# Attention: the first query product of batches 2 and 3 made in the last steps of the batch ahead

**Profiler page.** One profiled execution on the slowest core, in us unless ns is written; L12 is line 12 of the kernel. 1 busy time (PEld: TensorE's weight loads), 2 busy tenths in 40 slices (PEclk: granted clock), 3 DMA queues, 4 the chain that ended last, 5 costly groups with the idle time before them and its releaser, 6 DMA issues. The chain is left out here.

```text
span 1575.4 us, 18514 instructions
## 1 busy us (share of the span) xinstructions
PE 1402.0 (89%) x5788; PEld 555.9 (35%) x5788; DVE 1279.1 (81%) x1874; ACT 847.2 (54%) x1153; POOL 780.1 (50%) x643
## 2 busy tenths in 40 slices
PE   4899899898899568958998999999998888999998
PEld 1343333343344333323324333233333333343433
DVE  6888988988987797767997996996996797666654
ACT  3676566666544620014783575475476444656554
POOL 2998998998986261234631441350001233343342
PEclk8899999999999779977999999999999999999999
DMA  7454654555675899566414423332302300000000
GB/s 257 123 144 144 152 148 139 154 148 168 162 215 159 224 217 204 140 220 130 85 25 95 91 38 86 81 61 57 77 11 35 84 1 1 27 1 27 1 27 27
DMA packets 155440, 164.81 MB, mean 105 GB/s; under 512 B 95936, under 2 KB 95936, under 8 KB 154576
## 3 DMA queue, kind: packets, MB, share of 16 engines
q1 hardware_dynamic: 123200, 126.82, 30.7%
q0 software_dynamic: 7168, 25.17, 6.9%
q10 hardware_dynamic: 24976, 11.64, 2.8%
HBM read 140.07 MB, written 19.33 MB: 101 GB/s over the span
## 5 line engine op out<-in xcount | busy, mean ns | idle before, releaser
L1680 DVE TENSOR_REDUCE att_mx<-att_ring 128x1 f32<-128x512 f32 x512 | 320.1, 683 | 7.7 <-PE att_ring L1366 6.3
L444 POOL TENSOR_TENSOR ssm_dBu<-ssm_du,ssm_BC 128x1024 f32<-128x1024 f32 x128 | 304.0, 2386 | 20.1 <-DVE ssm_du L480 18.0
L1555 ACT ACTIVATE att_Pr<-att_psT 128x1024 f32<-128x1024 f32 x256 | 248.2, 1022 | 116.9 <-PE att_psT L1386 115.2
L294 PE MATMUL ssm_psY<-ssm_hC,ident 128*128 128x512 f32 x512 | 245.3, 612 | 16.8 <-DVE ssm_hC L500 12.1
L1947 POOL TENSOR_TENSOR mlp_both<-mlp_first,mlp_third 128x512 f32<-128x512 f32 x88 | 126.6, 1439 | 218.4 <-ACT mlp_first L2067 104.2
L394 ACT ACTIVATE ssm_dA<-ssm_delta,ssm_negA 128x512 f32<-128x512 f32 x256 | 165.0, 681 | 122.9 <-DVE ssm_hC L500 121.4
L545 DVE TENSOR_TENSOR_SCAN ssm_dA<-ssm_dA,ssm_dBu 128x512 f32<-128x512 f32 x160 | 191.9, 1217 | 30.4 <-ACT ssm_dA L394 27.9
L2181 DVE SCALAR_TENSOR_TENSOR mlp_first<-mlp_psQ,mlp_s_gu,mlp_first 128x512 f32<-128x512 f32 x176 | 131.6, 748 | 96.8 <-ACT mlp_first L2067 86.4
L2000 PE MATMUL mlp_psD<-mlp_Wd,mlp_hT 128*128 128x512 f32 x352 | 158.3, 594 | 2.9 <-DVE X L2128 2.9
L294 PEld LDWEIGHTS ssm_psY<-ssm_hC,ident 128*128 128x128 f32 x512 | 98.1, 195 | 155.2 <-issue 105.4
L1987 PE MATMUL mlp_psQ<-mlp_xh,late_Vgu 128*128 128x512 f16 x352 | 134.9, 383 | 17.3 <-DVE mlp_first L2181 14.5
(11 more groups left out here) (296 smaller groups left out, 2160.2 us busy)
## 6 DMA issues: line engine op xcount, KB each, us to landing
ssm_BC<-bc_rows SPq DMA_DIRECT2D x128, 512.0 KB, 4.9
moe_W<-in_masksT POOLq DMA_DIRECT2D x32, 512.0 KB, 9.3
late_words<-in_gate_upT SPq DMA_DIRECT2D x32, 176.0 KB, 3.9
X<-in_x SPq DMA_DIRECT2D x4, 1024.0 KB, 10.5
rows<-moe_XP SPq DMA_DIRECT2D x4, 1024.0 KB, 15.9
vals<-ssm_v_out ACTq DMA_DIRECT2D x12, 272.0 KB, 4.4
att_V<-vals SPq DMA_DIRECT2D x3, 1088.0 KB, 5.4
keys<-ssm_zs ACTq DMA_DIRECT2D x12, 256.0 KB, 4.5
```

The lines of the kernel that those rows point to most:

```text
L294: nc.tensor.matmul(psY[:, w, :], ident[:], hC[:, w, g % RC, :], start=False, stop=(n == DS - 1)).then_inc(summed, 1)
L444: nc.gpsimd.tensor_tensor(dBu[:, g % RB], du[:, b % 2, hh * W:(hh + 1) * W, :], BC[:, g % RING, 0, :].unsqueeze(1).broadcast_to([P, W, S]) ...
L1555: nc.scalar.activation(Pr[:, i % NP_], psT[:, i % 2], ACT.Exp).then_inc(exp_done, 1)
L1680: nc.vector.tensor_reduce(mx[:, m % 3, qt, row_order(j)], bank(("score", i)), AX.X, ALU.max, negate=True).then_inc(maxed, 1)
```

**Old kernel.**

- time, median of 3 runs: 1579.45 us (1576.74 to 1581.62)
- the profiled execution: 1577.26 us, span 1575.4 us
- busy: TensorE / VectorE / ScalarE / GpSimd: 1402.0 / 1279.1 / 847.2 / 780.1 us
- first and last query product (all batches): start at 710.6 and 1102.5 us
- row transposes of batch 2, of batch 3: start at 961.07 and 1085.07 us

**Computes.**

```python
x = x + _L1_xattn_ref(_layernorm(x, axis=-1), ctx_1024, pos, pos, Wq, Wkv, Wout, bout)

def _L1_xattn_ref(x, ctx, pos_map, ctx_pos_map, Wq, Wkv, Wout, bout):
    ...
    q = (x @ Wq).reshape(b, n, N_HEADS, HEAD_DIM)
    k, v = jnp.split(ctx @ Wkv, 2, axis=-1)
    ...
    q = apply_axial_rope(q, pos_map)
    k = apply_axial_rope(k, ctx_pos_map)
    logits = jnp.einsum('bqhd,bkhd->bhqk', q, k) * scale
    w = jax.nn.softmax(logits, axis=-1)
    attn = jnp.einsum('bhqk,bkhd->bqhd', w, v)
    return attn.reshape(b, n, N_HEADS * HEAD_DIM) @ Wout + bout
```

**Patch.** For batches 2 and 3 the four row transposes are issued in steps 27 and 28 of the batch ahead, two in each, into banks of the ring; VectorE copies them out instead of ScalarE. The first query product is made in steps 29 to 32, one quarter (two records) in each; in step 33 VectorE rotates it, ScalarE makes its high part and VectorE its low part. In step 33 the rotation stands before the normalising of the last group of results. The opening of batches 2 and 3 then starts with `turn_heads(0)`. The turned rows lie in what was `xo`, and the turned heads in the first half of `Pr`: the two tiles change places, in batches 0 and 1 as well. VectorE normalises the next batch's rows in step 26 and decodes in steps 28 and 30 (before: rows in 26 and 27, decoding in 26 and 30).

```diff
@@ -1061,7 +1061,8 @@
         stats = sb("stats", [P, TILES, 6])
         Pr = sb("Pr", [P, NP_, 2, S])
         Vgu, words, sign, shift, heads, xo, Wout, bout = (late.Vgu, late.words, late.sign, late.shift, late.heads, late.xo, late.Wout, late.bout)
-        xT = Pr[:, 0:2].rearrange("p i w s -> p (i w) s")
+        xT = xo
+        oT = Pr[:, 0:2].rearrange("p i w s -> p (i w) s")
         key_rows, key_sin = xn[:, 0:2], xn[:, 2, :]
         room = Vgu[:].rearrange("p g o -> p (g o)").bitcast(F32)
         returned_to = (Pr[:, 2:4].rearrange("p i w s -> p (i w) s"), room[:, 0:NT * D].rearrange("p (t d) -> p t d", d=D),
@@ -1103,6 +1104,7 @@
         LEAD = 6
         EARLY = STEPS - NT
         KEYS_AT, BIAS_AT = 1, 5
+        ROWS_AT, QUERY_AT = STEPS - 5, STEPS - 3
         BACK_AT = {0: 2, 6: 1}
         ADD_AT = {1: 0, 9: 1, 17: 2, 23: 3}
 
@@ -1123,15 +1125,23 @@
             for s in range(-LEAD, STEPS + NT):
                 yield s, divmod(s, NT), divmod(s + LEAD, NT)
 
+        def early_rows(b):
+
+            return 1 <= b < B - 1
+
         def ring_order(b):
 
-            order = [(b, "proj", k) for k in range(NT if b else 2 * NT)]
+            order = [(b, "proj", k) for k in range(1 if b >= 2 else 0, NT if b else 2 * NT)]
             for s, (g, kt), (m, mk) in steps():
                 for n in range(NT):
                     if m < NG:
                         order.append((b, "score", (m * NT + mk) * NT + n))
                 if kt == 1 and g >= 1:
                     order.append((b, "results", g - 1))
+                if early_rows(b) and s in (ROWS_AT, ROWS_AT + 1):
+                    order.extend((b + 1, "row", 2 * (s - ROWS_AT) + n) for n in range(2))
+                if early_rows(b) and s == QUERY_AT:
+                    order.append((b + 1, "proj", 0))
             return order
 
         order = [item for b in range(B) for item in ring_order(b)]
@@ -1187,7 +1197,7 @@
             a_.sems.extend(p_.sems)
             marks.append(dict(turned=turned, lo_done=lo_done, maxed=maxed, nmT_done=nmT_done, o_done=o_done, av_done=av_done, LAST=LAST,
                               rot_done=rot_done, nm_done=nm_done, o_turned=o_turned, rstd_done=rstd_done, consts=consts,
-                              biased=biased, keys_done=keys_done))
+                              biased=biased, keys_done=keys_done, xT_done=xT_done, proj=proj))
 
             def claim(pe, item):
 
@@ -1200,12 +1210,35 @@
                         pe.wait_ge(marks[of]["maxed"], n + 1)
                     elif kind == "results":
                         pe.wait_ge(marks[of]["o_done"], n + 1)
+                    elif kind == "row":
+                        pe.wait_ge(marks[of]["xT_done"], n + 1)
                 return bank(item)
 
             def stack_parts(eng, k):
                 s, t = ORDER[k]
                 eng.wait_ge(twin_done, 2 * k + 2)
                 eng.dma_start_transpose(dst[s][:, :, t * P:(t + 1) * P], parts[k % 4].rearrange("p h x -> p (h x)")).then_inc(stacked[k % 4], 16)
+
+            def turn_early(pe, t):
+                pe.wait_ge(xn_done, t + 1)
+                out = claim(pe, ("row", t))
+                for c in range(DT):
+                    mm = nc.tensor.transpose(out[:, c * P:(c + 1) * P], xn[:, t, c * P:(c + 1) * P], ident[:])
+                mm.then_inc(turned, 1)
+
+            def keep_early(dve, t):
+                dve.wait_ge(turned, t + 1)
+                if t == 0:
+                    dve.wait_ge(prev["proj"], prev["LAST"])
+                nc.vector.tensor_copy(xT[:, :, t * P:(t + 1) * P], bank(("row", t)).rearrange("p (c k) -> p c k", c=DT)).then_inc(xT_done, 1)
+
+            def query_part(pe, c):
+                out = claim(pe, ("proj", 0)) if c == 0 else bank(("proj", 0))
+                if c == 0:
+                    pe.wait_ge(xT_done, 1)
+                mm = nc.tensor.matmul(out, xT[:, c, 0:P], Wq[:, c, :], start=(c == 0), stop=(c == DT - 1))
+                if c == DT - 1:
+                    mm.then_inc(proj, 1)
 
             def project(pe, k):
                 s, t = ORDER[k]
@@ -1345,7 +1378,7 @@
                         pe.wait_ge(wout_in, 32)
                     if c == 0:
                         pe.wait_ge(xo_done, NT)
-                    mm = nc.tensor.matmul(psT[:, t // 2, t % 2, :], xo[:, c, t * P:(t + 1) * P], Wout[:, c, :], start=(c == 0), stop=(c == DT - 1))
+                    mm = nc.tensor.matmul(psT[:, t // 2, t % 2, :], oT[:, c, t * P:(t + 1) * P], Wout[:, c, :], start=(c == 0), stop=(c == DT - 1))
                     if c == DT - 1:
                         mm.then_inc(o_proj, 1)
 
@@ -1425,9 +1458,10 @@
                     project(pe, 7)
 
                 def project_next():
-                    for n in range(NT):
-                        turn_rows(n)
-                    project(pe, 0)
+                    if not early_rows(b - 1):
+                        for n in range(NT):
+                            turn_rows(n)
+                        project(pe, 0)
                     turn_heads(0)
                     turn_heads(1)
                     project(pe, 1)
@@ -1471,6 +1505,11 @@
                     continue_out(s, 3)
                     if kt == 1 and g >= 1:
                         turn_results(g - 1)
+                    if early_rows(b) and s in (ROWS_AT, ROWS_AT + 1):
+                        for n in range(2):
+                            ahead_of[b + 1].turn_early(pe, 2 * (s - ROWS_AT) + n)
+                    if early_rows(b) and 0 <= s - QUERY_AT < DT:
+                        ahead_of[b + 1].query_part(pe, s - QUERY_AT)
 
             def on_scalar(act):
                 def keep_turned(t):
@@ -1484,7 +1523,7 @@
 
                 def keep_heads(t):
                     act.wait_ge(h_turned, t + 1)
-                    nc.scalar.activation(xo[:, :, t * P:(t + 1) * P], psV[:, t % 2, :].rearrange("p (c k) -> p c k", c=DT), ACT.Copy).then_inc(xo_done, 1)
+                    nc.scalar.activation(oT[:, :, t * P:(t + 1) * P], psV[:, t % 2, :].rearrange("p (c k) -> p c k", c=DT), ACT.Copy).then_inc(xo_done, 1)
 
                 def keep_results(g):
                     act.wait_ge(av_done, NT * (g + 1))
@@ -1522,9 +1561,11 @@
                             high_parts(act, k + 2)
 
                 def keep_next():
-                    for n in range(NT):
-                        keep_turned(n)
-                    high_parts(act, 0)
+                    if not early_rows(b - 1):
+                        for n in range(NT):
+                            keep_turned(n)
+                    if not early_rows(b - 1):
+                        high_parts(act, 0)
                     keep_heads(0)
                     keep_heads(1)
                     high_parts(act, 1)
@@ -1555,6 +1596,8 @@
                             nc.scalar.activation(Pr[:, i % NP_], psT[:, i % 2], ACT.Exp).then_inc(exp_done, 1)
                     if kt == 0 and g >= 1:
                         keep_results(g - 1)
+                    if early_rows(b) and s == QUERY_AT + DT:
+                        ahead_of[b + 1].high_parts(act, 0)
                     if g == -1 and kt == 1 and b >= 1:
                         keep_codes(nc, act, late, b - 1)
                 if first:
@@ -1659,7 +1702,7 @@
                     if b == 1:
                         for t in range(NT):
                             normalise_rows(dve, t)
-                    for k in range(LAST):
+                    for k in range(1 if early_rows(b - 1) else 0, LAST):
                         rotate(dve, chain, k)
                         low_parts(dve, k)
 
@@ -1681,15 +1724,25 @@
                         done = ADD_AT.get((s + LEAD) * NT + n)
                         if done is not None and not first:
                             add_projection(done)
+                    if early_rows(b) and s == QUERY_AT + DT:
+                        ahead_of[b + 1].rotate(dve, chain, 0)
                     if kt == 1 and g >= 1:
                         normalise(g - 1)
-                    if kt == 2 and NG - 2 <= g < NG:
+                    if early_rows(b) and s == QUERY_AT + DT:
+                        ahead_of[b + 1].low_parts(dve, 0)
+                    if not early_rows(b) and kt == 2 and NG - 2 <= g < NG:
                         decode(g - NG + 2)
-                    if b + 1 < B:
-                        after = ahead_of[b + 1]
-                        if b and EARLY - 2 <= s < EARLY:
-                            for t in (2 * (s - EARLY + 2), 2 * (s - EARLY + 2) + 1):
-                                after.normalise_rows(dve, t)
+                    if early_rows(b):
+                        if s == EARLY - 2:
+                            for n in range(NT):
+                                ahead_of[b + 1].normalise_rows(dve, n)
+                        if s in (ROWS_AT, ROWS_AT + 1):
+                            for n in range(2):
```

(13 more changed lines are left out.)

**Effect.** The edit hardly moved the run time (+0.38%).

The changed kernel took 1587.25 us (median of 20 runs, 1578.9 to 1589.61), the kernel before 1579.54 us (20 runs, 1576.46 to 1585.05). The ratio of the two is 1.0038 with a 95% interval of 1.0028 to 1.0049: about 6.0 us lost, 4.4 to 7.7 us by the interval (the medians lie 7.7 us apart). The profiled execution took 1584.79 us, its span is 1582.9 us. TensorE's and ScalarE's busy shares hardly move, so the place has to be found by stretches.

The account below looks back on a forecast made before the run. TensorE was taken as the limit at both ends: 3.6 us paid in the last steps against 2.75 us given back, 1.7 us lost over two passages. Allowing more PE slack, it forecast no change, 1580.5 us, range 1575 to 1585.5 us.

Parts of the forecast that it names:

- nothing later gives it back, since scores follow directly on the products: After the opening's products, batches 2 and 3: the 0.9 us lost per passage, 1.7 us for both, is not recovered later.
- that wait: Opening of batches 2 and 3: head transposes wait for the last normalising, which comes behind VectorE's rotation of 2.2 us.
- TensorE orders the work at both ends: Last steps and next opening: PE is the limit in both, busy 12.12 of batch 1's last 12.70 us.
- The price of the last steps: Last steps: 2.1 us of transposes plus 2.6 us of product, 0.58 us idle, 0.5 us for waits; 3.6 us paid.
- hidden waits: Last steps: waits on exponentials hidden in modelled ends, allowed for with another 0.5 us.
- more slack than that: PE: some more slack than the rows show, allowed for in forecasting no change, 1580.5 us.
- What the opening gives back: Opening before the second product: 7.85 us before, 5.1 us needed after, so 2.75 us back, not the full 5.7.
- The sum: Both passages: last steps' 3.6 us against the opening's 2.75 us, 0.9 us lost each, 1.7 us for both.
- The forecast's own way to a slower time: Both passages: 4.7 us PE work unhidden, heads wait 0.5 us more, 2.5 us lost twice; slower by over 0.3%: chance 0.17.

**Why the prediction was wrong.**

The forecast was 1580.5 us, no change, with a range up to 1585.5 us; the median is 1587.25 us. A passage, below, is the last steps of a batch (from the first scores of step 27) and the opening of the next, up to its first score; the change acts on two.

- **The main cause of the loss** is the order of two pieces of work on VectorE in step 33. The rotation of the early product (2.2 us) stands ahead of the last normalising, for which TensorE's head transposes wait: 2.50 us without work, and then a granted clock of 0.54 over 3.69 us. With these two pieces turned round and nothing else, the kernel took 0.9989 of the time before (0.9975 to 1.0004), where the change as made took 1.0038 (1.0028 to 1.0049). In the traces the turn is worth 1.69 us of wait and 1.70 us of clock in the first passage and as much in the second, 6.8 us in two.
- **The step that failed** is "nothing later gives it back, since scores follow directly on the products": it took the rest of the opening, from the second product to the first score, as unchanged. In the first passage it went from 14.70 to 16.40 us, with the same work for TensorE, which came to it behind the wait; all of the 1.70 us lie in the second product, of which most ran at half clock. The prediction had named that wait and given it its time, but had put no price on what the clock does after it, though the trace of the kernel before had a row for that: in the opening of batch 1 TensorE waits 3.50 us, and the product behind it took 4.45 us where others took 3.60 us. With the wait filled by three matmuls whose results are not used, the same stretch took 14.70 us at a clock of 1.00 in both passages, with transfers beside the product still (a DMA share of 0.86 in the first passage; 0.77 over the slow product). So the price is the clock's and not the transfers'.
- **TensorE orders the work at both ends: right.** In the last steps PE's busy time rose from 12.12 to 16.74 us and its idle time fell from 0.64 to 0.07 us.
- **The price of the last steps was undersized.** The forecast was 3.6 us with 0.5 us of hidden waits allowed; measured were 4.05 us. TensorE got 4.62 us more to do and used up 0.57 us of idle time; nothing beyond the idle time that the profile of before shows was hidden. The prediction had then taken some 0.6 us off its own sum for more slack than that; that slack was not there.
- **What the opening gives back was right:** 2.75 us forecast up to the second product, 2.92 us measured, the wait behind the rotation among it.
- **The sum.** For two passages the forecast was 1.7 us lost. The clock adds 2 x 1.70 us, the last steps 2 x 0.43 us, and the opening up to the second product takes off 2 x 0.17 us: 5.7 us by the stretches, against 6.0 us (4.4 to 7.7) by the times. One stretch that holds both passages, from the first scores of step 27 of batch 1 to the load of the MLP's weights, says the same: 266.17 us before, 271.77 us with the change, 268.21 us with the wait filled, and 264.94 us with the two pieces turned round.
- **The forecast's own way to a slower time was mispriced.** It had the added work wholly unhidden and a wait longer by half a microsecond, 1584.5 us. The wait was no longer than forecast; the clock that came after it took the time out of the range.

That moving work into the full last steps is by itself no large loss is shown by a run in which only the row transposes were moved: 1.75 us more there, 2.33 us less in the opening, and 0.9992 of the time before (0.9979 to 1.0005). All of the change, with the normalising put ahead of the rotation, came to the same 0.57 us less in a passage by the stretches, and neither gain is clear of the measurement's noise.

**What to carry to other kernels.**

When work is taken off a busy engine's queue, look at what was covering its waits: here the row transposes and the product that were moved away had kept TensorE busy while VectorE finished the heads, and where only the transposes were moved, the product alone still covered it. A wait of some length that appears on TensorE should be priced twice, once as idle time and once as the slower records that may come behind it, read from rows with a low granted clock. And a piece of work brought forward on a helper engine belongs behind whatever the limiting engine waits for next.

**What the runs showed of the hardware.**

- Behind the wait of 2.5 us the clock fell in both passages. It stayed at 1.00 behind the 0.81 us that was left of the same wait with the normalising put first, and behind the 0.72 us that TensorE waits for the results in the kernel before and with the row transposes alone brought forward. In one passage the eight transposes after the wait still took 1.09 us, and only the product was slow; in the other the transposes took 1.44 us. Either way, from the load of V to the first score the two took the same time (21.27 and 21.26 us).
- The price of such a wait isn't the same each time. The opening of batch 1, whose order the change leaves alone, has a wait of 3.5 us for the normalised rows in every trace; the first product behind its transposes took 4.45 us in the kernel before and 3.60 in the changed one, and 4.75 us with the normalising put first, 3.60 us with the wait filled and 4.61 us with the rows alone brought forward. The row transposes and the product of that opening, in the kernel before and in the changed one:

```profile
core 0: us, PE busy (x) PEld busy (x) DVE busy (x) ACT busy (x) POOL busy (x), PEclk, DMA share, GB/s
835.12:843.04 7.92, 7.92 (x24) 4.98 (x25) 1.32 (x3) 2.39 (x4) 0.00 (x0) 0.66 0.25 70
837.82:844.61 6.79, 6.79 (x25) 4.39 (x26) 1.32 (x3) 2.33 (x4) 0.00 (x0) 0.78 0.26 79
```

- So two traces can't simply be held against each other from end to end. This opening is 1.13 us shorter in the changed kernel's profiled execution, with no edit that accounts for it; for that reason the two are only 4.48 us apart from batch 1's load of V (830.32 and 833.01) to the load of the MLP's weights (1213.33 and 1220.50), where the two passages alone make 5.7 us. And of the 7.5 us between the two spans, 2.4 us arise before the first query product of batch 0 (710.6 and 713.0), up to which the change moves no work.
